# A selective-scan block whose products with C are shared by VectorE and GpSimd: eleven of 32 on GpSimd instead of ten, and a ring of three results instead of four

### What is the reference?

```python
def _selective_scan(u, delta, A, Bp, Cp, Dk):
    def step(h, inp):
        d_t, u_t, b_t, c_t = inp
        dA = jnp.exp(d_t[..., None] * A)
        h = h * dA + (d_t * u_t)[..., None] * b_t[:, None, :]
        y_t = jnp.einsum('bdn,bn->bd', h, c_t)      # the products with C, summed over the 16 states
        return (h, y_t)
    ...
y_dirs = jax.vmap(_direction)(u_dirs, x_proj_w, dt_proj_w, dt_proj_b, A_logs_k, Ds_k)   # two directions
y_scanned = y_dirs[0] + jnp.flip(y_dirs[1], axis=1)
y_gated = y_scanned * z
return y_gated @ out_proj_w.T
```

### Which lines change?

GpSimd's list of units becomes explicit and covers both directions: five units of the first (as before: 1, 4, 7, 10, 13) and six of the second (17, 19, 22, 24, 27, 29 instead of 17, 20, 23, 26, 29). VectorE keeps 21 products. The ring hc has three places instead of four. As a batch now has an odd number of products on either side, the places of both rings depend on the batch's parity p.

```diff
-        POOL_N = [n for n in range(NS - 2) if n % 3 == 1]
-        NP = len(POOL_N)
-        ND = NS - NP
-        RING = 4
+        POOL_U = [1, 4, 7, 10, 13, 17, 19, 22, 24, 27, 29]
+        NP = len(POOL_U)
+        ND = UN - NP
+        RING = 3
         RINGP = 2
...
         def on_pool(u):
-            return u % NS in POOL_N
+            return u in POOL_U
...
         def dve_units(i, u):
-            return 2 * ND * i + sum(1 for v in range(u) if not on_pool(v))
+            return ND * i + sum(1 for v in range(u) if not on_pool(v))
         def pool_units(i, u):
-            return 2 * NP * i + sum(1 for v in range(u) if on_pool(v))
+            return NP * i + sum(1 for v in range(u) if on_pool(v))
...
-            def times_c(i, u):
+            def times_c(i, u, p):
                 k, n = u // NS, u % NS
-                if n == POOL_N[0]:
+                if u == min(v for v in POOL_U if v // NS == k):
                     gp.wait_ge(c_in[k], 16 * i + 16)
...
-                gp.tensor_tensor(hp[:, m % RINGP, :].rearrange("p (j t) -> p j t", j=J), dbu_s[:, u % SLOTS, :, 1:LP],
+                gp.tensor_tensor(hp[:, (m + NP * p) % RINGP, :].rearrange("p (j t) -> p j t", j=J), dbu_s[:, u % SLOTS, :, 1:LP],
...
-                        mm = pe.matmul(y_ps[:, a:b], ident[:, :], hc[:, (dve_units(0, u) + 2 * ND * p) % RING, a:b],
+                        mm = pe.matmul(y_ps[:, a:b], ident[:, :], hc[:, (dve_units(0, u) + ND * p) % RING, a:b],
```

More of the change, by code:

```diff
@@ L191, in early_fusion_kernel @@
         rank_ps, cnt_ps, inv_ps = up_ps[:, 0, :, :], up_ps[:, 1, :, :], dn_ps
+        assert 2 * ND % RING == 0 and 2 * NP % RINGP == 0
         assert NH * E <= 512 and 2 * NX <= 512
@@ L571, in body @@
                     if u and on_pool(u - 1):
-                        times_c(i, u - 1)
+                        times_c(i, u - 1, p)
             times_sigmoid(0)
@@ L952, in add @@
                     for a, b in HALVES:
-                        mm = pe.matmul(y_ps[:, a:b], ident[:, :], hp[:, pool_units(0, u) % RINGP, a:b], start=False, stop=last)
+                        mm = pe.matmul(y_ps[:, a:b], ident[:, :], hp[:, (pool_units(0, u) + NP * p) % RINGP, a:b], start=False, stop=last)
                     mm.then_inc(hp_free, 1)
@@ L1125, in times_c @@
                 h = da_ps[:, u % 2, 0:J * LP].rearrange("p (j t) -> p j t", j=J)[:, :, 1:LP]
-                dve.tensor_tensor(hc[:, (m + 2 * ND * p) % RING, :].rearrange("p (j t) -> p j t", j=J), h, c_all[k][:, n:n + 1, :].to_broadcast([128, J, L]), ALU.mult)\
+                dve.tensor_tensor(hc[:, (m + ND * p) % RING, :].rearrange("p (j t) -> p j t", j=J), h, c_all[k][:, n:n + 1, :].to_broadcast([128, J, L]), ALU.mult)\
                    .then_inc(hc_full, 1)
```

### What did one profiled run look like?

How to read it: one execution, slowest core, us unless ns; L and a number is a source line. 1 busy time by engine, 2 the same in 40 slices (tenths; PEclk the granted TensorE clock), 3 DMA queues, 4 the chain that set the end, 5 groups by cost and what they waited for, 6 DMA issues and landing times. The chain is left out here.

```text
span 3201.5 us, 43945 instructions
## 1 busy us (share of the span) xinstructions
PE 2897.8 (91%) x11164; PEld 1807.1 (56%) x11164; DVE 2754.8 (86%) x2074; ACT 2299.8 (72%) x5804; POOL 2760.7 (86%) x1184
## 2 busy tenths in 40 slices
PE   6899999999999999999999999999999987389998
PEld 4455555555555555555555555555555553256665
DVE  1999999999999999999999999999999999732322
ACT  4778877877777777787777777777888875334433
POOL 3999999999999999999999999999999998434343
PEclk7999999999999999999999999999999999689999
DMA  5233333333333333333333333333333332312221
GB/s 176 105 128 133 133 126 122 122 132 133 133 127 117 119 121 123 132 133 131 124 133 133 133 133 131 131 124 121 123 129 133 125 122 89 77 53 62 63 60 49
DMA packets 72409, 375.30 MB, mean 117 GB/s; under 512 B 17738, under 2 KB 42884, under 8 KB 55492
## 3 DMA queue, kind: packets, MB, share of 16 engines
q1 hardware_dynamic: 63748, 351.30, 31.5%
q0 software_dynamic: 8512, 22.46, 2.4%
HBM read 343.01 MB, written 30.71 MB: 117 GB/s over the span
## 5 line engine op out<-in xcount | busy, mean ns | idle before, releaser
L546 POOL TENSOR_TENSOR dbu_s<-rows_bc,du 128x1644 f32<-128x1644 f32 x512 | 1728.6, 3387 | 36.2 <-POOL hp L558 23.0
L776 ACT ACTIVATE da_ps<-delta,a_neg 128x274 f32<-128x274 f32 x3072 | 1343.5, 479 | 446.6 <-DVE hc L1126 369.8
L1115 DVE TENSOR_TENSOR_SCAN da_ps<-da_ps,dbu_s 128x825 f32<-128x825 f32 x704 | 1314.1, 1867 | 47.6 <-ACT da_ps L776 47.6
L958 PE MATMUL y_ps<-hc,ident 128*128 128x512 f32 (+1 forms) x2816 | 1134.7, 527 | 120.1 <-DVE hc L1126 119.6
L958 PEld LDWEIGHTS y_ps<-hc,ident 128*128 128x128 f32 x2816 | 511.1, 192 | 602.4 <-issue 378.2
L1126 DVE TENSOR_TENSOR hc<-da_ps,rows_bc 128x822 f32<-128x822 f32 x704 | 714.7, 1015 | 75.0 <-DVE da_ps L1115 2.8
L558 POOL TENSOR_TENSOR hp<-dbu_s,rows_bc 128x822 f32<-128x822 f32 x320 | 569.2, 1779 | 56.3 <-DVE dbu_s L1115 56.0
L1115 DVE TENSOR_TENSOR_SCAN dbu_s<-da_ps,dbu_s 128x825 f32<-128x825 f32 x320 | 597.4, 1867 | 0.0
L953 PE MATMUL y_ps<-hp,ident 128*128 128x512 f32 (+1 forms) x1280 | 494.1, 508 | 0.0
L953 PEld LDWEIGHTS y_ps<-hp,ident 128*128 128x128 f32 x1280 | 243.1, 190 | 199.2 <-issue 153.6
L899 PE MATMUL misc<-hx,inT 96*128 96x274 f32 x1152 | 286.3, 399 | 2.1 <-DVE diag_d L1095 1.5
(11 more groups left out here) (154 smaller groups left out, 2926.7 us busy)
## 6 DMA issues: line engine op xcount, KB each, us to landing
rows_bc<-bc_rows SPq DMA_DIRECT2D x128, 2192.0 KB, 8.9
xt<-in_patches SPq DMA_DIRECT2D x32, 591.0 KB, 3.8
h<-h_s SPq DMA_DIRECT2D x32, 222.8 KB
xh<-h SPq DMA_DIRECT2D x32, 222.8 KB
rows<-xh SPq DMA_DIRECT2D x32, 148.5 KB
rows<-xh SPq DMA_DIRECT2D x32, 147.0 KB
rows_bc<-in_w_head SPq DMA_DIRECT2D x1, 4096.0 KB, 12.1
rows<-xh SPq DMA_DIRECT2D x32, 115.5 KB
```

The source lines that it names most:

```text
L546: gp.tensor_tensor(dbu_s[:, s:s + 2, :, 1:LP], b_all[k][:, n:n + 2, :].unsqueeze(2).to_broadcast([128, 2, J, L]), du[:, k, :, :].unsqueeze ...
L776: e = act.activation(da_ps[:, u % 2, LP * j + 1:LP * j + LP], delta[:, k, j, :], ACT.Exp, scale=a_neg[:, J * k + j, n:n + 1])
L958: mm = pe.matmul(y_ps[:, a:b], ident[:, :], hc[:, (dve_units(0, u) + 2 * ND * p) % RING, a:b], start=False, stop=last)
L1115: dve.tensor_tensor_scan(o, a, b, 0.0, ALU.mult, ALU.add).then_inc(scan_ok, 1)
```

### What were the times without the change?

| | before |
|---|---|
| median of 3 runs | 3203.05 us |
| profiled execution, its own time | 3203.33 us |
| its span | 3201.5 us |
| granted TensorE clock, mean | 0.975 |
| TensorE busy | 2897.8 us (91%) |
| VectorE busy | 2754.8 us (86%) |
| ScalarE busy | 2299.8 us (72%) |
| GpSimd busy | 2760.7 us (86%) |

### Did it help?

The kernel now needs 0.64% more time.

The kernel after the change takes 3224.32 us (median of four runs, 3222.93 to 3225.03) against 3203.16 us before (also four runs); the ratio is 1.0064, with a 95% interval of 1.0047 to 1.0082. It is slower by 21 us.

A forecast was written before the change was run, and what follows sets the result against it. GpSimd was to become the limit: 81.79 us of own work plus 1.95 us gives 83.74 us per batch, 0.67 us more than now. Over about 30 batches that adds 20 us: 3222 us, range 3209 to 3237.

The forecast's parts named there:

- The main cause: GpSimd in the batches: its own work of 81.79 us plus the eleventh product makes it the limit, 83.74 us per batch.
- The size of the product: GpSimd's eleventh product: 1.69 us if the next instruction follows at once, 2.06 us with the gap; 1.95 us was taken.
- What VectorE was spared was lost: VectorE in the batches: the 1.12 us freed per batch is lost, as VectorE then waits for GpSimd.
- The step that was wrong: VectorE's waits in the batches: it was to wait for GpSimd's products with B; no separate size given.
- The ring of three places: VectorE's result ring: should cost little, as GpSimd's products with B hold VectorE back sooner and TensorE adds results promptly.

### Why was the prediction right, and where it erred?

The forecast was 3222 us, slower with a chance of 0.82; measured were 3224.32 us against 3203.16 us before. The cause and its size came out as forecast; the path by which VectorE is held back did not.

**The main cause: the eleventh product made GpSimd the slowest engine of a batch.** Moving one of a batch's 32 products with C from VectorE to GpSimd gives GpSimd more work than it had room for. Before the change VectorE ran without a wait in front of a scan, and GpSimd had a single real wait, for a scan, about 1.3 us a batch. GpSimd's own work, the length of a batch less these waits, was 83.03 - 1.30 = 81.73 us and is 83.69 - 0.04 = 83.65 us now, and the batch is 83.69 us instead of 83.03. With two thirds of one GpSimd product left out of each batch and nothing else altered, the kernel took 3197.1 us instead of 3224.3, less than the kernel before the change (ratio 0.9974, interval 0.9963 to 0.9985); with two thirds of one VectorE product left out instead it stayed at 3222.9 us.

**The size of the product.** The added product was put at 1.95 us, between the 1.69 and 2.06 us that such products need from their start to the next instruction's; GpSimd's own work grew by 83.65 - 81.73 = 1.92 us. Taking the sum from the distances of starts and not from the spans was of use: GpSimd's products are listed with 1.73 to 1.86 us, and the next instruction starts about 0.05 us before such a span ends, or 0.22 us after it. The Trainium skill, "Perfetto Trace Analysis", section "GPSIMD Engine Instruction", advises the same, to time GpSimd by "the start-to-start spacing of consecutive instructions"; this case's traces agree, with 1.69 us of distance against 1.73 us of span for one product before the change (1553.00 to 1554.69 us).

**What VectorE was spared was lost.** One product less frees 1.12 us of VectorE, and the batch grew by 0.66, so 1.78 us of new idle time had to appear. Its waits for other engines grew from 0.32 us a batch (3.8 us in the twelve batches from 1000 to 1997.5 us) to 1.94 us (23.1 us in 11.9 batches), which is 1.62 us of them; the rest was not traced.

**The step that was wrong: how VectorE is held back.** The prediction had VectorE wait for GpSimd's products with B. No wait of VectorE is put down to them. From 1000 to 1997.5 us it waits 12.7 us at the gate, because TensorE gets GpSimd's last product but one of a batch late, comes late to the additions behind it, and the gate needs the finished sum: from 300 to 2500 us TensorE waited for that product once in each of 26 batches, 57.8 us in all, and never before the change. VectorE waits another 10.4 us for ScalarE's exponentials. From 300 to 2500 us that is 23.5 us, of which 22.6 come behind a ScalarE that waits for a projection of TensorE, where TensorE's granted clock had fallen (0.77 to 0.86 in the 12 us ahead), and 0.9 behind one that waits for GpSimd's delta. With the other choice of units (18, 20, 22, 24, 26, 28 in the second direction) nearly all of it, 42.7 of 43.7 us, comes through delta. In one case ScalarE waited 2.12 us for it, and the scan 1.85 us for ScalarE.

The two waits stand in for each other. In a batch without a wait for ScalarE, VectorE stood still 3.21 us at the gate (1161.46 us); in one where it had already lost 2.63 us to ScalarE, it was 0.31 us (1412.66 us). The sum came out right since a full engine sets the length of a batch by whichever path the others are held.

**The ring of three places.** The shorter ring for VectorE's results was to cost little, for the reason that products with B hold VectorE back. That reason fell with the step above, so the claim came out for another one, that GpSimd is the last anyway: with four places again and eleven products on GpSimd the kernel took 3223.1 us, and a batch 83.67 us. What three places would cost beside ten products on GpSimd was not run.

**Not the number alone.** The places of the products count too. With eleven products on GpSimd and even units in the second direction the kernel took 3210.3 us and a batch 83.27 us: the idle time ahead of GpSimd's products with B, nearly all of it gaps behind its products with C, fell from 15.8 to 7.9 us in twelve batches, and 6.0 us of waiting for a free place of GpSimd's own ring came in. That wait appeared only in batches where TensorE's granted clock had fallen (83.4 to 85.1 us a batch); the others took 82.8 to 83.0 us. Even so it was slower than before the change (ratio 1.0017, interval 1.0007 to 1.0026).

**Not the clock.** TensorE's mean granted clock fell from 0.975 to 0.958. GpSimd's own instructions did not get longer (see below), so a slower TensorE could lengthen a batch only by making GpSimd wait. From 300 to 2500 us GpSimd's waits for all other engines together were 3.7 us, 0.14 us a batch, and they had been 39.7 us before the change; a batch grew by 0.66 us. With the shortened GpSimd product the clock was 0.968, still lower than before, and that kernel was faster than before. The clock did decide where VectorE stood still, as told above. Why it fell was not tested. Some of the falls follow the new waits of TensorE for GpSimd: it was 1.00 until TensorE had stood still 2.91 us for a product, and 0.50 in the 3 us from 1572 us on.

**Not contention of the two engines.** The Trainium skill, "Perfetto Trace Analysis", section "Optimizing Scalar/DVE Operations", warns that moving work between VectorE and GpSimd may not help as they share a read port. Here VectorE's scans and its products with C each read one operand from PSUM and one from SBUF, and the mean durations did not move with the change: 1867 to 1866 ns for a scan, 1015 to 1014 ns for VectorE's product, 3386 to 3390 ns for GpSimd's product with B.

### What carries over to other kernels?

Before work goes from a full engine to another, count as the receiver's room only its real waits for others, not the small gaps between its instructions: a GpSimd that waits 1.28 us a batch has no room for a product of 1.9 us, though its busy share (86%) was the same as VectorE's. The same product costs the receiver 1.9 us and spares the giver 1.12 us, so near balance the trade loses. Shortening one instruction on each of two suspected engines, one at a time, tells in two runs which of them sets the time. To ask whether a third engine or its clock is behind a loss, add up the waits of the full engine for it: they bound what it can cost.

### What did the runs show of the hardware that was not expected?

A GpSimd instruction that must wait until the product right ahead of it is done starts 0.22 us after the end of that product; one that need not starts about 0.05 us before it. In start-to-start distance the same product so costs 2.06 or 1.80 us (1569.74 to 1571.80, and 1561.25 to 1563.05 us). With units chosen so that three fewer products with B a batch have to wait like this, the gaps halved (15.8 to 7.9 us in twelve batches).

A fall of TensorE's clock reached engines that do not depend on it at the full clock. In the kernel with these units and two places in GpSimd's ring, batches took 82.8 to 83.0 us at a granted clock of 1.00, and 83.4 to 85.1 us where it had fallen (mean of the batch 0.96 to 0.98), as GpSimd then waited for TensorE to free a place. In the changed kernel, whose units stand further apart, GpSimd never waited for TensorE from 300 to 2500 us.
